# A serial scan on TensorE without the 256-column warm-up product in the steps that carry other work

**Profiler page.** How to read it: one execution, slowest core, us unless ns; L and a number is a source line. 1 busy time by engine, 2 the same in 40 slices (tenths; PEclk the granted TensorE clock), 3 DMA queues, 4 the chain that set the end, 5 groups by cost and what they waited for, 6 DMA issues and landing times.

```text
span 519.7 us, 9547 instructions; the slowest of 8 cores (511.1 to 519.7 us)
## 1 busy us (share of the span) xinstructions
PE 456.9 (88%) x3765; PEld 256.3 (49%) x3765; DVE 196.3 (38%) x575; ACT 158.9 (31%) x631; POOL 28.2 (5%) x60
## 2 busy tenths in 40 slices
PE   1386799999999999999999999999878878689987
PEld 0143455554545544445545454465445534348776
DVE  2546544022441521241523054403454772532522
ACT  1012123622235322335223623462250024026020
POOL 2108100000000000000000000000000000000000
PEclk9998799999999999999999999999996998989999
DMA  4393410000100020100010020000100100000000
GB/s 111 94 258 120 120 22 0 1 3 1 32 1 1 16 61 1 33 1 1 21 41 1 2 47 16 1 2 1 32 0 2 30 1 1 1 2 1 0 7 6
DMA packets 24388, 14.23 MB, mean 27 GB/s; under 512 B 20786, under 2 KB 23346, under 8 KB 24082
## 3 DMA queue, kind: packets, MB, share of 16 engines
q1 hardware_dynamic: 24056, 12.89, 9.5%
q10 hardware_dynamic: 288, 0.73, 0.5%
HBM read 10.19 MB, written 3.42 MB: 26 GB/s over the span
## 4 chain that ended last, share of the span: by engine, by line
PE 75%; DVE 12%; ACT 5%; issue 4%; DMA 3%; POOL 1%; SPq 0%; DVEq 0%; ACTq 0%; POOLq 0%
PE bank L863 73%; DVE negmax L1457 2%; DMA residual<-in_x 2%; ACT probs L1227 1%; ACT L1248 1%; DVE parts L1276 1%; ACT L1227 1%; PE bank L1098 1%; POOL rstd L847 1%; DMA parts_dram<-parts 1%; PE bank L895 1%; DMA L_queries<-parts_dram 1%; DVE parts L1278 1%; ACT probs_left L1227 1%; DVE projected L1279 1%
## 5 line engine op out<-in xcount | busy, mean ns | idle before, releaser
L863 PE MATMUL bank<-warm_columns,warm_weights 128*128 128x512 bf16 (+2 forms) x997 | 246.5, 313 | 5.4 <-ACT probs L1227 3.2
L863 PEld LDWEIGHTS bank<-states_and_inputs,params 128*65 128x65 f32 x1022 | 101.7, 137 | 125.4 <-ACT states_and_inputs L1248 115.4
L1248 ACT ACTIVATE states_and_inputs<-bank 64x1 f32<-64x1 f32 x511 | 83.9, 164 | 207.6 <-PE bank L863 207.5
L863 PE MATMUL bank<-states_and_inputs,params 128*65 128x1 f32 x1022 | 140.4, 206 | 1.1 <-ACT states_and_inputs L1248 0.9
L863 PEld LDWEIGHTS bank<-warm_columns,warm_weights 128*128 128x128 bf16 x997 | 90.2, 114 | 16.4 <-issue 7.9
L1457 DVE TENSOR_REDUCE negmax<-bank 128x2 f32<-128x320 f32 (+4 forms) x100 | 53.5, 548 | 58.5 <-PE bank L863 58.3
L1227 ACT ACTIVATE probs<-bank 128x512 f32<-128x512 f32 x64 | 37.1, 596 | 27.8 <-PE bank L863 27.3
L847 POOL TENSOR_TENSOR rstd<-rstd 128x1 f32<-128x1 f32 (+2 forms) x19 | 11.3, 592 | 439.3 <-DVE rstd L1321 439.3
L1473 DVE COPY attended<-bank 128x512 f32<-128x512 f32 (+1 forms) x10 | 5.8, 585 | 61.9 <-PE bank L863 61.9
L863 PE MATMUL bank<-L_queries,L_keys 102*128 102x128 bf16 (+4 forms) x224 | 24.2, 253 | 2.9 <-DVE L_queries L1412 1.9
L863 PE MATMUL bank<-L_keys,L_queries 96*128 96x160 bf16 (+2 forms) x96 | 24.9, 333 | 2.1 <-DVE negmax L1457 1.0
(11 more groups left out here) (170 smaller groups left out, 421.1 us busy)
## 6 DMA issues: line engine op xcount, KB each, us to landing
params<-in_params SPq DMA_DIRECT2D x1, 2125.0 KB, 16.7
parts_dram<-parts SPq DMA_DIRECT2D x10, 192.0 KB, 2.2
params<-in_params SPq DMA_DIRECT2D x1, 1670.0 KB, 11.1
L2S_keys<-parts_dram SPq DMA_DIRECT2D x8, 96.0 KB
parts_dram<-parts SPq DMA_DIRECT2D x3, 240.0 KB, 3.9
consts<-in_consts SPq DMA_DIRECT2D x1, 672.0 KB, 17.6
parts_dram<-parts SPq DMA_DIRECT2D x1, 576.0 KB, 3.1
L_queries<-parts_dram SPq DMA_DIRECT2D x1, 576.0 KB
```

What stands on the lines that cost most here:

```text
L863: return nc.tensor.matmul(out, lhsT, rhs, start=start, stop=stop, skip_group_check=True)
L1248: nc.scalar.activation(ZU[0:S, t:t + 1], SCAN[0:S, t:t + 1], ACT.Silu).then_inc(silu_ready, 1)
```

**Timings so far.**

| What | Value |
|---|---|
| Time, median of 3 runs | 521.58 us (521.19 to 523.64) |
| Profiled execution, span of its slowest core (its own time) | 519.7 us |
| Spans of the 8 cores | 511.1 to 519.7 us |
| Mean granted TensorE clock, core 0 | 0.974 of full speed |
| TensorE matmuls, busy | 456.9 us (88%) |
| Chain that ended last, TensorE's share | 75% |
| First and last start of the scan's products | 45.4 and 369.7 us |
| Warm-up products of 256 columns | 171 |

**Task.**

```python
def step(s, u_t):
    s = jax.nn.silu(s @ A.T) + u_t
    return (s, s)
_, states = jax.lax.scan(step, jnp.zeros((builder_state.shape[0], S), U.dtype), U.transpose(1, 0, 2))
...
x = _L0_xattn_ref(x, ctx_1024, ...)   # B=4, T=512, D=128, the scan inside
x = _L1_xattn_ref(x, ctx_1024, ...)   # cross-attention, 16 heads, 154 keys
x = _L2_xattn_ref(x, ctx_1024, ...)   # causal self-attention, cross-attention, MLP
x = _L3_xattn_ref(x, ctx_1024, ...)   # 16 heads of 64, causal
```

**Modification.**

`WARM_LESS` is the list of widths of the warm-up products in a scan step that holds other TensorE work. It becomes empty. Steps without other work keep their products of 512 and 128 columns, and the bursts keep theirs.

```diff
 FILLS = ["half", "warm", "L0 keys", "L0 values", "negmax", "scan", "L1 keys", "L1 values", "L2X keys", "L3 keys",
          "L3 values", "L2X values", "L2S values", "L2S keys"]
-WARM_LESS = (256,)
+WARM_LESS = ()
 BURST_WARM = (512,) * 4
```

**After the run.** Slower: a run takes 2.4% more time than it did.

The kernel took 535.29 us (median of 4 runs, 533.5 to 542.65) beside 521.69 us before: a ratio of 1.024, 95% interval 1.0203 to 1.0277. It is 2.4% slower, where 515.5 us was predicted. Each ratio here compares undisturbed runs with those of the kernel before taken beside them (their medians were 522.01 and 522.37 us beside the experiments), so it need not equal the ratio of two medians in a table.

What follows compares the result with a forecast made beforehand. Between 45 and 370 us the scan was taken to set the time, at 0.53 us a step. Gains of 3.3, 1.1 and 1.8 us made 6.2 us, from 521.6 to 515.4 us; predicted 515.5 us, range 511 to 520.5 us.

Steps and rivals of the forecast that it cites:

- light step: Scan step with a light piece: still 0.53 us with a warm-up product in the chain's shadow, so removing it gives nothing.
- long step: Scan step with a long piece, 0.69 us with eight products of probabilities and values; the warm-up ahead costs 0.11 us.
- 6.2 us in all: Estimated gain over long scan steps: 3.3 us attention products, 1.1 us turned maxima, 1.8 us projections, keys and others.
- The rival: In eight stretches of maxima the clock falls for some 14 steps each, costing 17 us, about 532 us; slower: chance 0.10.

**Why the prediction was wrong.**

The main cause is TensorE's clock. The 256-column products that lay in the shadow of the scan's chain (TensorE waits there for ScalarE's new state) cost no time, but they kept TensorE at its full clock. Without any of the 180 products the mean granted clock went from 0.977 to 0.895, and in 62 to 95 us, where the first layer's maxima run, core 0 had 0.52 in place of 1.00. Taking the product out of the 65 steps with maxima of scores alone gave 530.69 us, 1.6% slower; putting it back into those 65 alone gave 522.63 us, no different from before.

- **That a scan step of 0.53 us is set by TensorE waiting for ScalarE's new state, and that a light step gains nothing:** right in the step's length. A step with maxima and the plain one behind it take 1.06 us with and without the product. The step that failed is the conclusion that the product there is idle ballast. It buys the clock of the stretch, and at the lower clock the same two steps take 1.31 us, 0.25 more.
- **That a long step pays 0.11 us for the product ahead of its work, 6.2 us in all:** right in mechanism and nearly in size. On core 0, 29 steps with eight products of probabilities and values went from a median of 0.68 to 0.55 us, 3.8 us together, where 3.3 were forecast for 30. The forecast counted 171 products, those between 70 and 370 us; there are 180, and that did not decide anything.
- **That the clock falls only in an unlikely case, since plain steps keep their 640 columns and stand between the others:** this is the decision that turned the sign. The rival, that TensorE falls to the lower clock in the stretches of maxima, was named, and at 17 us nearly in size, but a slower kernel was given one chance in ten. Keeping the plain steps was no protection: on core 0 the clock fell at 148.54 us with maxima and plain steps of 640 columns alternating. The near size is in part luck: the longest low stretch, from 50 to 94 us on core 0, began in steps that prepare keys and values, which the rival left out.

A rough sum agrees. Averaged over the cores the span went from 515.4 to 527.1 us, 11.7 longer. At half clock for the missing share, a core spends 2 x 0.023 x 515 = 24 us at the lower level before, and 2 x 0.105 x 527 = 111 us after: 87 more. If each 1.31 us there holds 0.25 of loss, as in the pairs of maxima and plain steps, they cost 87 x 0.25 / 1.31 = 16.6 us. Against 11.7 measured that leaves 4.9 us of gain, near the 6.2 forecast. This is an estimate from means, not a measurement of single steps.

Which missing products cost how much isn't fully settled. The maxima carry most. Missing products in the steps that prepare keys and values delay the return of the clock after TensorE's waits at 40 to 56 us: with the product in the maxima alone, five of eight cores had 0.59 to 0.76 in 50 to 75 us; with it in the key and value steps too, all had 0.86 or more. The length of the wait doesn't explain it: core 0 after the change had waited 2.41 us and stayed low to 94 us, and before it had waited 5.43 us and was back at 1.00 from 60 us on. Attention products matter as well: with the product out of the 47 steps that hold them alone, three cores fell to 0.60 or 0.61 behind 345 us. No kernel of these was faster than the one before by more than its interval.

The Trainium skill, "TensorE: Matmul & The Clock Gate", section "What's actually happening", says that "the default state is throttled, and activity releases the throttle". The rows agree: TensorE's clock reads 1.00 or 0.50 (2.4 and 1.2 GHz) or a mean of the two, and with the warm-up products gone it stood at the lower for long stretches, as from 50 to 94 us on core 0.

**What to carry to other kernels.**

A warm-up product has two prices: its place in the queue, which is read from the step that holds it, and the clock, which is read from the whole stretch. From removing one whose step doesn't shorten without it, expect no gain and a possible loss of clock. Where long steps do shorten, look at the granted clock of every run of steps that loses the product, and judge by the slowest core: here a core that lost its clock took back what the others gained.

**What the runs showed that was not expected.**

- The same instructions in the same stretch ran at either clock. After the change core 6 had 1.00 in 62 to 95 us, where core 0 had 0.52, and ended 15.6 us earlier (515.3 against 530.9):

```profile
62.00:95.00 33.00, 31.47 (x284) 16.77 (x282) 10.69 (x27) 14.74 (x59) 0.00 (x0) 1.00 0.04 9
```

- With the product out of the 47 steps with attention products alone, the clock fell to 0.60 or 0.61 in a run of such steps in three of eight cores, with TensorE listed as busy for at least 16.99 of 17.00 us. The other five held 1.00 there.
- Most of the columns in other places gave most of the protection, not all: 321 x 128 columns added to plain steps for 180 x 256 taken from the others left the mean clock at 0.954, against 0.895 without them and 0.977 before. Since 11% fewer columns went in than came out, it isn't shown that their place alone made the rest of the difference.
